# Pre-norm graph attention on one core: x in a ring of 18 tiles, masks in a ring of 4, all engine orders drawn up anew

## The chip, the cores and the metric

The kernel runs on one core of one Trainium2 chip. The metric is the device time of one execution in microseconds (us); every run is timed on its own, and the median of the runs counts. TensorE is called PE here, VectorE DVE, ScalarE ACT, GpSimd POOL and SyncE SP, as in the profile.

## What is computed

There are 32 batches of x, each 512 channels by 1024 nodes, in f32. Each batch is normalized over its nodes and cut at zero, and goes through one attention layer whose scores are a sum of one number per row and one per column; the result is added to x.

```python
h = jnp.maximum(_layernorm(x, axis=-1), 0.0)
q = jnp.einsum('c,bcn->bn', wq, h)
k = jnp.einsum('c,bcn->bn', wk, h)
scores = q[:, None, :] + k[:, :, None]
scores = jnp.where(scores > 0, scores, 0.01 * scores)
att = jax.nn.softmax(scores, axis=-1)
agg = jnp.einsum('bcn,bmn->bcm', h, att)
out = jnp.einsum('oc,bcm->bom', adj, agg) + bm[None, :, None]
x = x + jax.nn.relu(out)
```

## The kernel before

No score matrix is ever built. A score is positive or not depending on where -k falls among the sorted q, so the softmax sum of a row is a sum over the nodes before that place plus a sum over those after it. The kernel sorts the rows y = adj h by q, builds running sums of them, and looks up two of them for every node. For one batch, with nodes in 8 tiles of 128 (t = 0 to 7):

- `layer_stats`, `mean_and_var` (DVE) and `inverse_root` (POOL) give mean and scale; `normalize` and `h_hi` (ACT) and `h_lo` (DVE) write h as two f16 halves.
- `y_tile` (PE, 24 matmuls into psY) multiplies them with the weights, `y_row` (ACT) copies each tile out into `yst`. `q_spread` (PE) and `q_row` (ACT) put q of all nodes on every partition.
- `q_and_k` (DVE) takes the maximum of q, `weights` (ACT) the exponentials. `rank_of` (DVE, one per tile) counts each node's rank and `rank_index` makes it an index; `sign` (ACT) does the same for k, and `table_rows` (DVE) makes the indices of the lookups.
- `compare` (DVE) and `masks` (ACT) write masks, from which `seeds` (PE, two f32 matmuls per tile into psC) forms the sums at which each partition's running sums begin.
- `scatter` (POOL, 8 indirect DMAs) writes the rows of `yst` to `ysort` in DRAM in the order of their rank. `load_sorted` (SP, 4 DMAs) reads them back into `tb`. `weight_prefix` (POOL), `weight_seeds` (PE), `weight_seeds_out` (ACT) and `weight_columns` (POOL) do the running sums of the exponentials; `sum_before` and `sum_after` (DVE, 16 steps, each on the one before) those of the rows.
- `write_row0` and `write_table` (SP) store them as a table in DRAM. `gather` (POOL, 8 indirect DMAs) fetches for each node its row into `gat`.
- `denominators` (DVE), `second_scaled` (ACT) and `combined` (DVE) make the result of each tile; `back` (PE, 8 groups of 4 transposes into two banks of psT), `relu` (ACT) and `add` (DVE) turn it round and add it to x in `x_sb`; `store` (SP) writes x out and `load_x` fetches a later batch into its place.

Each engine has its order written out by hand: one loop over periods, in which steps of up to four batches stand. An engine waits at each step until its semaphores are there, and what stands behind waits too. Some waits that later parts speak of: `scatter(b)` waits for the ranks, for `weights(b)`, and for the sorted rows of batch b-1 to be loaded, as there is one `ysort`. `gather(b)` waits for the table, the lookup indices, and for all 8 `back` of batch b-1, which read `gat`. `back(b, g)` waits for `add` of the group two before it, for the four `combined` that it reads (even g: tiles 0 to 3; odd g: tiles 4 to 7). In both kernels the first `denominators` of a batch waits for gathers 0 to 3 and the second for gathers 4 to 7.

Before the change `x_sb` holds 4 whole batches, and `load_x(b, o)` waits for `store(b-4, o)` to land; `mask` and `later` have a place for each of the 8 tiles. The masks (`masks`) wait for `seeds` of the same tile of the batch before.

## Time and profile before

| | |
|---|---|
| median of 3 runs | 1859.79 us (1852.95 to 1860.08) |
| the profiled execution, its own time | 1865.32 us |
| its span in the profile | 1863.4 us |
| granted TensorE clock, mean | 0.868 of 2.4 GHz |
| busy: PE, DVE, ACT, POOL | 80%, 79%, 72%, 43% of the span |
| DMA | 543.48 MB, mean 292 GB/s |

Busy shares are means over the whole span. The span of the profile is 1.9 us below that execution's own time, and the execution is 5.5 us above the median of the three runs. Line numbers (L399) are those of the kernel before. A line of the timeline gives start, duration, engine, line and instruction, how many of them it merges (x4), and in brackets how long the engine had been idle and what ended that. A line of the chain of waits gives start, duration and the piece of work that the end of the program was traced back to; "issue" is time in which the engine waited for nothing that the profile shows.

### The profile page before, as it was taken

The page shows a single profiled execution, that of the slowest core. Times are in us where ns is not written, and L with a number is a line of the kernel's source. Part 1 is how long each engine was busy: PE and PEld are TensorE (multiplying, and loading weights), DVE is VectorE, ACT ScalarE, POOL GpSimd, SP SyncE. Part 2 cuts the span into 40 slices and gives each one's busy share as a digit, 9 for nine tenths or more (in the row PEclk, how much of TensorE's full clock was granted, in tenths as well). Part 3 has the DMA queues.
Part 4 walks back from the last instruction along what each step waited for, and adds up shares of the span by engine and source line. Part 5 has one row for each costly group of instructions (what it writes and reads, how often), then busy time and mean ns, then how long its engine had stood idle before and what let it go on. Part 6 is the DMA issues. An engine that isn't in the chain of part 4 may idle for free.

```text
span 1863.4 us, 27536 instructions
## 1 busy us (share of the span) xinstructions
PE 1488.0 (80%) x8592; PEld 1035.0 (56%) x8592; DVE 1469.8 (79%) x2747; ACT 1342.9 (72%) x2341; POOL 803.5 (43%) x1015
## 2 busy tenths in 40 slices
PE   1888788888888878879888878887788888778953
PEld 1655565565566555556555556655556655556622
DVE  4578788788888789878788878887988788877773
ACT  2568777677777768877777777776877677777753
POOL 1244444453445444445445434544444444433441
PEclk9988899788899888889888889988889988889975
DMA  5067788887887988877988778897778798877776
GB/s 214 30 237 262 302 299 326 318 309 285 308 304 294 340 315 300 304 293 286 342 319 319 284 292 308 300 358 303 274 298 307 273 361 310 295 274 290 268 299 262
DMA packets 150117, 543.48 MB, mean 292 GB/s; under 512 B 18098, under 2 KB 18098, under 8 KB 133588
## 3 DMA queue, kind: packets, MB, share of 16 engines
q1 hardware_dynamic: 90756, 338.27, 48.2%
q0 software_dynamic: 57344, 202.93, 29.6%
q8 instruction: 68, 1.11, 0.2%
q10 hardware_dynamic: 1872, 0.53, 0.2%
q14 instruction: 77, 0.63, 0.1%
HBM read 271.59 MB, written 270.08 MB: 291 GB/s over the span
## 4 chain that ended last, share of the span: by engine, by line
DMA 38%; POOL 23%; issue 17%; DVE 8%; PE 8%; ACT 3%; SPq 3%; POOLq 0%; ACTq 0%; DVEq 0%
DMA ysort<-yst,rank 12%; POOL gat L399 12%; DMA tab<-tb 12%; DMA tb<-ysort 9%; POOL ysort L388 6%; DMA out_dram<-x_sb 4%; PE psY L900 4%; DVE x_sb L712 3%; DVE tb L739 2%; DVE tb L728 2%; POOL wsum L361 2%; SPq L254 1%; PE psC L918 1%; ACT psT L522 1%; PE psT L940 1%
## 5 line engine op out<-in xcount | busy, mean ns | idle before, releaser
L900 PE MATMUL psY<-w_sb,h_sb 128*128 128x257 f16 x6144 | 711.6, 275 | 18.4 <-DVE h_sb L639 18.4
L900 PEld LDWEIGHTS psY<-w_sb,h_sb 128*128 128x128 f16 x6144 | 602.5, 98 | 176.0 <-issue 88.1
L918 PE MATMUL psC<-yst,mask 128*128 128x512 f32 x1024 | 527.6, 660 | 39.4 <-ACT mask L503 39.3
L388 POOL DMA_INDIRECT ysort<-yst,rank x256 | 270.9, 1058 | 373.4 <-DVE rank L678 295.3
L940 PE MATMUL psT<-ident,gat 128*128 128x128 f32 x1024 | 225.4, 374 | 198.3 <-DVE x_sb L712 173.6
L399 POOL DMA_INDIRECT gat<-tab,ri x256 | 289.7, 1132 | 167.8 <-issue 143.6
L918 PEld LDWEIGHTS psC<-yst,mask 128*128 128x128 f32 x1024 | 208.5, 216 | 271.7 <-issue 216.8
L661 DVE SCALAR_TENSOR_TENSOR junk_d<-qrow,yst,tie 128x1024 int8<-128x1024 f32 x256 | 316.5, 1282 | 0.0
L480 ACT ACTIVATE junk_a<-qrow,kcol,qk_scale 128x1024 int8<-128x1024 f32 x256 | 314.5, 1231 | 0.0
L940 PEld LDWEIGHTS psT<-ident,gat 128*128 128x128 f32 x1024 | 163.9, 193 | 251.7 <-issue 225.2
L508 ACT ACTIVATE gat<-gat,bco 128x512 f32<-128x512 f32 x256 | 172.7, 712 | 164.0 <-DVE bco L698 164.0
L516 ACT ACTIVATE yst<-psY 128x514 f32<-128x514 f32 x256 | 150.6, 588 | 148.3 <-PE psY L900 148.2
L712 DVE TENSOR_TENSOR x_sb<-psT,x_sb 128x512 f32<-128x512 f32 x256 | 170.7, 684 | 46.6 <-ACT psT L522 46.2
L522 ACT ACTIVATE psT<-psT,bias,out_scale 128x512 f32<-128x512 f32 x256 | 184.0, 739 | 21.0 <-PE psT L940 18.3
L624 DVE BATCH_NORM_STATS2 stats<-x_sb 128x6 f32<-128x512 f32 x256 | 163.2, 681 | 33.3 <-DMA x_sb<-in_x_dram 32.9
L639 DVE SCALAR_TENSOR_TENSOR h_sb<-xn,h_sb 128x1024 f16<-128x1024 f32 x128 | 153.5, 1221 | 32.4 <-ACT xn L439 26.4
L705 DVE SCALAR_TENSOR_TENSOR gat<-gat,aco 128x512 f32<-128x512 f32 x256 | 174.8, 745 | 2.1 <-ACT gat L508 2.1
L439 ACT ACTIVATE xn<-x_sb,shift,rstd 128x1024 f32<-128x1024 f32 x128 | 154.5, 1231 | 21.6 <-POOL shift L349 21.4
L728 DVE SCALAR_TENSOR_TENSOR tb<-tb 128x512 f32<-128x512 f32 x224 | 167.4, 747 | 2.3 <-DMA tb<-ysort 1.1
L739 DVE SCALAR_TENSOR_TENSOR tb<-tb 128x512 f32<-128x512 f32 x224 | 167.0, 745 | 0.0
L447 ACT ACTIVATE h_sb<-x_sb,shift,rstd 128x1024 f16<-128x1024 f32 x128 | 157.7, 1235 | 0.0
L333 POOL TENSOR_TENSOR var_eps<-mean_var,eps 128x4 f32<-128x4 f32 x32 | 6.3, 198 | 345.7 <-DVE mean_var L633 345.7
(87 smaller groups left out, 1050.0 us busy)
## 6 DMA issues: line engine op xcount, KB each, us to landing
tab<-tb SPq DMA_DIRECT2D x128, 1032.0 KB, 7.3
tb<-ysort SPq DMA_DIRECT2D x128, 516.0 KB, 5.9
x_sb<-in_x_dram SPq DMA_DIRECT2D x128, 512.0 KB, 6.9
out_dram<-x_sb SPq DMA_DIRECT2D x128, 512.0 KB, 8.3
ysort<-yst,rank POOLq DMA_INDIRECT x256, 8.7
gat<-tab,ri POOLq DMA_INDIRECT x256, 8.6
gat<-in_adj_dram SPq DMA_DIRECT2D x4, 256.0 KB, 8.7
tab<-row SPq DMA_DIRECT2D x32, 2.0 KB
```

The lines of the kernel that those rows point to most:

```text
L388: nc.gpsimd.indirect_dma_start(ysort, bass.IndirectOffsetOnAxis(ap=rank[:, t:t + 1], axis=0), yst[:, t, :], None).then_inc(s_scat[t], 16)
L399: nc.gpsimd.indirect_dma_start(gat[:, t, :], None, tab[b % 2], bass.IndirectOffsetOnAxis(ap=ri[:, b % 2, t:t + 1], axis=0))\
L480: nc.scalar.activation(junk_a[:, t % 2, :], qrow[:, :], ACT.Sign, bias=kcol[:, b % 2, t:t + 1], scale=qk_scale[:, 0:1], accum_out=ssum[:, ...
L522: nc.scalar.activation(psT[:, g % 2, :], psT[:, g % 2, :], ACT.Relu, bias=bias[:, o:o + 1], scale=out_scale[:, o:o + 1]).then_inc(s_relu, 1)
L661: nc.vector.scalar_tensor_tensor(junk_d[:, t % 2, :], qrow[:, :], yst[:, t, QC:QC + 1], tie[:, lo:lo + N], ALU.subtract, ALU.is_gt, accum_ ...
L705: nc.vector.scalar_tensor_tensor(gat[:, t, 1:O + 1], gat[:, t, 1:O + 1], aco[:, t:t + 1], gat[:, t, RW + 1:RW + O + 1], ALU.mult, ALU.add) ...
L712: nc.vector.tensor_tensor(xt, psT[:, g % 2, :], xt, ALU.add).then_inc(s_added, 1)
L728: nc.vector.scalar_tensor_tensor(s1, ys, u1, last, ALU.mult, ALU.add).then_inc(s_ch, 1)
L739: nc.vector.scalar_tensor_tensor(ys, ys, nu2, last, ALU.mult, ALU.add).then_inc(s_ch, 1)
L900: step = nc.tensor.matmul(psY[:, t % 2, j, 0:WB], h_sb[:, hp, c, t * P:(t + 1) * P], w_sb[:, wp, c, j * WB:(j + 1) * WB], start=(c == 0 an ...
L918: step = nc.tensor.matmul(psC[:, i, :], mask[:, t % MB, i, :], yst[:, t, 1:O + 1], start=(t == 0), stop=(t == NT - 1))
L940: step = nc.tensor.transpose(psT[:, g % 2, u * P:(u + 1) * P], gat[:, 4 * h + u, 1 + o * P:1 + (o + 1) * P], ident[:, :])
```

## The change

x is held by tiles: `x_sb` has 18 tiles of [128, 1024], tile o of batch b in place (4b + o) mod 18, and `load_x(b, o)` waits for the store of the tile 18 tiles earlier. `mask` and `later` have 4 places instead of 8, so `masks(b, t)` waits for `seeds` four tiles earlier and `compare(b, i)` for the mask two pairs earlier. `ones` and `minus_ones` move into memory of `gat` that only the preparation uses. The first batch's statistics come ahead of the preparation of the weights on DVE, its first two tiles of `normalize`, `h_hi` and `h_lo` ahead of the copies `w_hi` and `w_lo`, and its four x tiles ahead of the weights in SP's queue. No operation on the data is added or removed.

```diff
-    XS = 4
-    MB = NT
+    XT = 18
+    MB = 4
-        x_sb = sb("x_sb", [P, XS, CT, N], f32)
+        x_sb = sb("x_sb", [P, XT, N], f32)
-        later = sb("later", [P, NT, P], bf16)
+        later = sb("later", [P, MB, P], bf16)
+        def x_slot(b, o):
+            return (b * CT + o) % XT
             def load_x(b, o):
-                if b >= XS:
-                    sp.wait_ge(x_stored[o], 16 * (b - XS + 1))
+                if b * CT + o >= XT:
+                    old_b, old_o = divmod(b * CT + o - XT, CT)
+                    sp.wait_ge(x_stored[old_o], 16 * (old_b + 1))
...
+            def next_x(b, o):
+                if b * CT + o >= XT:
+                    load_x(b, o)
             for k in PERIODS:
+                if is_batch(k + 2):
+                    next_x(k + 2, 3)
+                if is_batch(k):
+                    for i in range(0, 4):
+                        load_sorted(k, i)
+                if is_batch(k - 2):
+                    for i in range(2, 4):
+                        store(k - 2, i)
+                if is_batch(k + 3):
+                    for i in range(0, 2):
+                        next_x(k + 3, i)
                 if is_batch(k):
                     write_row0(k)
-                    for i in range(0, 3):
+                    for i in range(0, 4):
                         write_table(k, i)
                 if is_batch(k - 1):
-                    store(k - 1, 0)
...
+                    for i in range(0, 2):
+                        store(k - 1, i)
+                if is_batch(k + 3):
+                    next_x(k + 3, 2)
...
             def masks(b, t):
-                if b >= 1:
-                    act.wait_ge(s_C, (b - 1) * NT + t + 1)
+                if b * NT + t >= MB:
+                    act.wait_ge(s_C, b * NT + t - MB + 1)
...
+            for o in range(2):
+                normalize(0, o)
+                h_hi(0, o)
             w_hi()
...
             def compare(b, i):
-                if b >= 1:
-                    dve.wait_ge(s_mask, (b - 1) * NT + 2 * i + 2)
+                if b * NT + 2 * i + 2 > MB:
+                    dve.wait_ge(s_mask, b * NT + 2 * i + 2 - MB)
...
+            for o in range(CT):
+                layer_stats(0, o)
+            mean_and_var(0)
             weights_prep()
...
+            for o in range(2):
+                h_lo(0, o)
+            w_lo()
```

Of the five orders, three places are shown in full.

**POOL, one period in the middle of the program.** L388 is `scatter`, L399 `gather` (L392 and L403 after the change). A scatter belongs to the batch behind the one that is gathered. Before:

```order
L388 DMA ysort<-yst,rank 1024x516 x2
L399 DMA gat<-tab,ri 128x1032 x8
L388 DMA ysort<-yst,rank 1024x516 x6
```

Now:

```order
L392 DMA ysort<-yst,rank 1024x516 x4
L403 DMA gat<-tab,ri 128x1032 x4
L392 DMA ysort<-yst,rank 1024x516
L403 DMA gat<-tab,ri 128x1032
L392 DMA ysort<-yst,rank 1024x516 x3
L403 DMA gat<-tab,ri 128x1032 x3
```

Between the first gather and the last scatter stand now five gathers and four scatters, where eight and six stood, and the last three gathers come behind the last scatter.

**PE, one period in the middle.** L900 is `y_tile` (24 each), L909 `q_spread`, L918 `seeds` (2 each), L928 and L929 `weight_seeds`, L940 `back` (4 each); in the changed kernel these are L959, L968, L977, L987, L988 and L999. Before:

```order
L909 MATMUL psY<-ident,yst 128x128 x4
L940 MATMUL psT<-ident,gat 128x128 x8
L909 MATMUL psY<-ident,yst 128x128 x4
L940 MATMUL psT<-ident,gat 128x128 x24
L918 MATMUL psC<-yst,mask 128x512 x4
L900 MATMUL psY<-w_sb,h_sb 128x257 x48
L918 MATMUL psC<-yst,mask 128x512 x2
```

Now:

```order
L959 MATMUL psY<-w_sb,h_sb 128x257 x168
L987 MATMUL psT<-wsums,before 128x1
L988 MATMUL psT<-wsums,not_before 128x1
L959 MATMUL psY<-w_sb,h_sb 128x257 x24
L999 MATMUL psT<-ident,gat 128x128 x4
L968 MATMUL psY<-ident,yst 128x128 x8
L999 MATMUL psT<-ident,gat 128x128 x20
L977 MATMUL psC<-yst,mask 128x512 x4
L999 MATMUL psT<-ident,gat 128x128 x8
L977 MATMUL psC<-yst,mask 128x512 x12
```

The last two groups of `back` stood ahead of all `seeds` and stand now behind the first two of them; the tiles of `y_tile` stood among the `seeds` and now all come behind; `weight_seeds` stands between `y_tile` 6 and 7.

**DVE, the running sums of one batch, now** (L753 and L764 are `sum_before` and `sum_after`, L730 is `combined` of the batch before, L737 `add`):

```order
L753 SCALAR_TENSOR_TENSOR tb<-tb,psC 128x512
L730 SCALAR_TENSOR_TENSOR gat<-gat,aco 128x512
L753 SCALAR_TENSOR_TENSOR tb<-tb 128x512
L764 SCALAR_TENSOR_TENSOR tb<-tb,psC 128x512
L753 SCALAR_TENSOR_TENSOR tb<-tb 128x512
L764 SCALAR_TENSOR_TENSOR tb<-tb 128x512
L753 SCALAR_TENSOR_TENSOR tb<-tb 128x512
L764 SCALAR_TENSOR_TENSOR tb<-tb 128x512
L730 SCALAR_TENSOR_TENSOR gat<-gat,aco 128x512
```

Before, all eight `combined` stood ahead of the first `sum_before`. Four of them now stand among the sums (two of these here), with the second `denominators`, which waits for gathers 4 to 7, ahead of the first sum; of the two `add` that stood near the end of the sums one is left ahead of `q_and_k`.

## Rows read from the trace of the kernel before

**Rows 1.** Busy time of the engines on the page: us, share of span, instructions.

```profile
PE 1488.0 (80%) x8592; PEld 1035.0 (56%) x8592; DVE 1469.8 (79%) x2747; ACT 1342.9 (72%) x2341; POOL 803.5 (43%) x1015
```

**Rows 2.** Chain of waits, one period from table write to table write.

```profile
940.09 7.97 DMA tab<-tb
...
950.37 1.16 POOL gat L399
...
969.10 7.16 DMA ysort<-yst,rank
976.40 4.00 DMA tb<-ysort
...
981.46 0.76 DVE tb L728
...
993.99 7.97 DMA tab<-tb
```

**Rows 3.** Timeline of DVE, L645, at two ends of the steady part, 28 periods apart.

```profile
167.88 0.22 DVE L645 TENSOR_SCALAR kcol<-yst,qk_scale 128x8 f32<-128x8 f32 x1
...
1717.39 0.22 DVE L645 TENSOR_SCALAR kcol<-yst,qk_scale 128x8 f32<-128x8 f32 x1
```

**Rows 4.** Timeline of PE, last `back`, first two `seeds`, last four `y_tile` of that period.

```profile
947.98 1.09 PE L940 MATMUL psT<-ident,gat 128*128 128x128 f32 x4 [0.65 <-DVE x_sb L712]
948.86 6.17 PE L918 MATMUL psC<-yst,mask 128*128 128x512 f32 x8
...
975.89 10.88 PE L900 MATMUL psY<-w_sb,h_sb 128*128 128x257 f16 x96
```

**Rows 5.** Timeline of DVE after `q_and_k` begins in that period, and its last sums.

```profile
942.47 1.27 DVE L661 SCALAR_TENSOR_TENSOR junk_d<-qrow,yst,tie 128x1024 int8<-128x1024 f32 x1
...
945.41 0.68 DVE L712 TENSOR_TENSOR x_sb<-psT,x_sb 128x512 f32<-128x512 f32 x1
...
982.91 0.74 DVE L739 SCALAR_TENSOR_TENSOR tb<-tb,psC 128x512 f32<-128x512 f32 x1
...
990.86 0.75 DVE L739 SCALAR_TENSOR_TENSOR tb<-tb 128x512 f32<-128x512 f32 x1
...
993.38 0.22 DVE L645 TENSOR_SCALAR kcol<-yst,qk_scale 128x8 f32<-128x8 f32 x1
```

**Rows 6.** Timeline of POOL, last gather and the scatter behind it.

```profile
960.73 1.18 POOL L399 DMA_INDIRECT gat<-tab,ri  x1 [0.31 <-issue]
962.22 1.00 POOL L388 DMA_INDIRECT ysort<-yst,rank  x1 [0.30 <-issue]
```

**Rows 7.** Busy by stretch; behind the engines the granted clock, DMA share, GB/s.

```profile
949.00:953.00 4.00, 4.00 (x6) 1.54 (x5) 3.59 (x6) 4.00 (x7) 2.12 (x2) 0.50 1.01 357
953.00:957.00 4.00, 4.00 (x24) 2.52 (x23) 3.96 (x7) 1.32 (x4) 3.29 (x3) 0.87 0.97 308
```

**Rows 8.** DMA rate in 40 equal slices of 1.35 us, 940 to 994 us.

```profile
GB/s 416 391 453 396 420 428 275 313 393 371 278 339 312 320 289 396 421 419 416 428 407 420 414 408 406 180 134 269 182 349 382 372 254 38 0 0 0 44 440 398
```

**Rows 9.** `denominators` behind the last gather: same period, and the program's last batch.

```profile
970.36 0.17 DVE L694 TENSOR_TENSOR d<-rcol,gat 128x4 f32<-128x4 f32 x1 [2.40 <-DMA gat<-tab,ri]
...
1838.27 0.94 POOL L399 DMA_INDIRECT gat<-tab,ri  x1 [0.30 <-issue]
...
1844.63 0.17 DVE L694 TENSOR_TENSOR d<-rcol,gat 128x4 f32<-128x4 f32 x1 [2.85 <-DMA gat<-tab,ri]
```

**Rows 10.** POOL's copy L361 in `weight_prefix`: min, median, max ns of 32.

```profile
L361 POOL COPY wsum<-tb x32: 201/703/4823, 106.4 to 1809.9; 128x16 f32<-128x16 f32 x32
```

**Rows 11.** Timeline of the opening, all engines.

```profile
16.68 1.28 DVE L758 TENSOR_REDUCE gat<-gat 128x1 f32<-128x512 f32 x2 [1.55 <-DMA gat<-in_L_gnn_wk_dram]
...
27.80 4.83 DVE L624 BATCH_NORM_STATS2 stats<-x_sb 128x6 f32<-128x512 f32 x8
...
43.42 2.36 ACT L439 ACTIVATE xn<-x_sb,shift,rstd 128x1024 f32<-128x1024 f32 x2
...
45.96 21.95 PE L900 MATMUL psY<-w_sb,h_sb 128*128 128x257 f16 x180 [0.79 <-DVE h_sb L639]
```

**Rows 12.** The last batch's last table write, on SP's queue.

```profile
1818.31 1.15 SPq L241 DMA_DIRECT2D tab<-tb  x1
```

More of the change, by code:

```diff
@@ L527, in _ @@
             for k in PERIODS:
-                if is_batch(k + 1):
-                    for t in range(0, 2):
-                        masks(k + 1, t)
-                if is_batch(k + 2):
+                if is_batch(k):
+                    y_row(k, 6)
+                if is_batch(k - 1):
+                    weight_seeds_out(k - 1)
+                    sign(k - 1, 7)
+                if is_batch(k - 2):
+                    second_scaled(k - 2, 7)
+                if is_batch(k):
+                    y_row(k, 7)
@@ L532, in _ @@
                     for t in range(2, 4):
-                        normalize(k + 2, t)
+                        masks(k, t)
+                if is_batch(k - 2):
+                    relu(k - 2, 6)
                 if is_batch(k - 1):
-                    for t in range(6, 8):
-                        relu(k - 1, t)
-                if is_batch(k + 1):
-                    for t in range(0, 2):
-                        sign(k + 1, t)
-                if is_batch(k + 2):
-                    y_row(k + 2, 0)
+                    r_exp(k - 1)
@@ L546, in _ @@
-                if is_batch(k + 2):
-                    y_row(k + 2, 1)
-                if is_batch(k + 1):
-                    masks(k + 1, 4)
-                    sign(k + 1, 2)
+                        later_normalize(k + 1, t)
                 if is_batch(k):
                     for t in range(0, 2):
-                        second_scaled(k, t)
-                if is_batch(k + 1):
-                    for t in range(5, 7):
-                        masks(k + 1, t)
+                        sign(k, t)
@@ L557, in _ @@
+                    first_row(k)
+                if is_batch(k - 1):
+                    for t in range(0, 2):
+                        second_scaled(k - 1, t)
+                if is_batch(k + 1):
+                    y_row(k + 1, 0)
+                if is_batch(k - 1):
+                    for t in range(2, 4):
+                        second_scaled(k - 1, t)
+                if is_batch(k + 1):
+                    y_row(k + 1, 1)
                 if is_batch(k):
                     for t in range(2, 5):
-                        second_scaled(k, t)
+                        sign(k, t)
@@ L560, in _ @@
                 if is_batch(k + 1):
-                    masks(k + 1, 7)
+                    y_row(k + 1, 2)
+                if is_batch(k - 1):
+                    second_scaled(k - 1, 4)
                 if is_batch(k):
-                    second_scaled(k, 5)
+                    sign(k, 5)
+                if is_batch(k + 1):
+                    for t in range(3, 5):
+                        y_row(k + 1, t)
+                if is_batch(k - 1):
+                    for t in range(5, 7):
+                        second_scaled(k - 1, t)
@@ L852, in _ @@
                 if is_batch(k - 3):
-                    add(k - 3, 0)
+                    combined(k - 3, 7)
                 if is_batch(k - 2):
@@ L860, in _ @@
                 if is_batch(k - 3):
-                    for i in range(2, 4):
-                        add(k - 3, i)
+                    add(k - 3, 1)
                 if is_batch(k - 1):
@@ L946, in _ @@
                 if is_batch(k):
-                    for t in range(6, 8):
-                        y_tile(k, t)
+                    y_tile(k, 6)
                 if is_batch(k - 1):
```

325 lines of the change are left out of this document (161 added, 164 removed).

## The prediction

> **What bounds the kernel now.** I read the page first. No engine is full: PE and DVE are busy 80% and 79% of the span [rows 1], so the time is set by waits. The chain of waits says which ones: it repeats once per batch, and the reader is to see one closed loop in it [rows 2]. The last table write starts at 940.1 and lands after 8.0 us; the first gather of POOL starts at 950.4; eight gathers and six scatters are issued one by one, the last scatter at 969.1; it lands 7.2 us later; the sorted rows are loaded at 976.4; the sums begin at 981.5; the next table write is at 994.0. That is 53.9 us, and this period is one of the good ones: the 28 periods between the two rows of L645 take 1549.5 us, 55.3 each [rows 3]. An edit that leaves these links as they are changes nothing; one that shortens POOL's piece between first gather and last scatter helps, if nothing else gets longer.
>
> I count from the start of `q_and_k`, 939.5 in this period (993.4 less the 53.9) [rows 5].
>
> **The change, part by part.**
>
> *The opening.* Statistics of the first batch stood behind the weights, at 27.8, and PE's unbroken stream of `y_tile` began at 46.0 [rows 11]. Now they come first, in a time in which DVE waits for wk until 16.7 anyway, and half of h is made while the weights are turned. Behind `w_hi`, which ends about 1 us before `w_lo` (27.8), are left two `h_hi` and two `normalize` on ACT at 1.2 us each [rows 11]; the stream needs the first three of them and one `h_lo`, as long again: 26.8 + 4 x 1.2 = 31.5, instead of 46.0. **-14 us**, once. Between 11 (x loads crowd the weights) and 15.
>
> *POOL's order, first part: when the first gather may start.* It needs the table, the indices, and the last `back` of the batch before, which reads `gat`. In this period that `back` starts at 948.0 and ends at 949.1, 9.6 us after the start of `q_and_k`, 1.3 us ahead of the gather [rows 2, 4]: the table (948.1 landed) and it come together. The new PE order puts two `seeds` ahead of the last two `back`. On DVE the way to the fourth `add` is: ranks began at +3.0 with two `add` ahead and begin at +2.4 with one; two ranks, index and `compare` took 2.9 (942.5 to 945.4); with two `add` of 0.6 that is +6.5 [rows 5]. PE starts the sixth `back` 0.2 later and frees itself 0.9 later, as at 948.0 to 948.9 [rows 4]: `seeds` at +7.6. Two `seeds` took 6.0 us (948.9 to 954.9) because the granted clock was 0.50, the 1.2 GHz level, from 949 to 953 after a stretch of a few transposes with waits between them, and rose in 953 to 957 (0.87) [rows 4, 7]. The stretch before `seeds` has the same kind of work now, so I take 6.0 again: +13.6. Two `back` at the full level, 0.65 each (half of the 1.1 at 948.0, and a wait): +14.9. POOL's start behind it: 1.3 at most [rows 2, 4], and I take 1.0, since the table is then long there: first gather at **+15.9, where it was +10.9**. 5 us lost. Four scatters stand ahead of it and end at about +12: free.
>
> *Second part: what lies between.* A gather takes 1.48 us from start to start (950.4 to 960.7 in seven), a scatter 1.38 (962.2 to 969.1 in five) [rows 2, 6]. Before, the last scatter started 18.7 us after the first gather. Now there are five gathers and three scatters between: 11.5. So the last scatter is at +27.4 (it was +29.6), and the last gather, now behind it, at 15.9 + 7 x 1.48 + 4 x 1.38 = **+31.8**.
>
> *Third part: what the sums wait for.* The sorted rows would let them begin about at +37. But in DVE's order the second `denominators` stands ahead of the first sum now, and it waits for the last gather. From its issue to `denominators` took 9.6 us in this period and 6.4 us at the end of the program, where nothing else moves [rows 9]. The trace doesn't show it beside the sorted load alone; these are the two ends, and I take 7.5: the DMA was full (380 to 430 GB/s) in this part before [rows 8], now three gathers, four sorted loads and one store meet there, and the rest of x has been moved into the empty slices at 984 to 992. Last gather at +39.3. `denominators` 0.8. Then 16 sums and, new among them, 4 `combined` of the same size, 0.66 each (982.9 to 990.9 in twelve) [rows 5]: 13.2. One `add` 0.6 and 0.1: **the next `q_and_k` at +54.0, where it was +53.9**.
>
> *PE's own loop.* From G, the last gather's landing, ACT must do `second_scaled` 4, `sign` 5 and `y_row` 3 before PE may do `y_tile` 5 to 7. That is 0.8 for `denominators`, 2.6 on ACT, 8.3 for three tiles (four took 10.9 [rows 4]), 0.5 for `weight_seeds` and 2.2 for the last `y_row` and the spreading of q: 14.4 us, against 14.7 on DVE. So it is just covered, and it becomes the bound if anything in it grows; the 2.6 and the 2.2 are estimates from instructions of 0.6 to 1.2 us.
>
> *What makes a period longer than its walk.* 55.3 less 53.9 is 1.4 us. Part is the table's landing, which no longer decides; part is POOL's copy L361, median 0.70 us but up to 4.8 [rows 10], which stays exposed. I take 1.0. So 55.0 against 55.3: 28 x -0.3 = **-8 us**.
>
> Here a rule of the Trainium skill is to be weighed. The rows first: the copy mostly takes 0.70 us though it runs among the sums of DVE, and 4.8 at the worst [rows 10]. The Trainium skill (SBUF — State Buffer, "SBUF: two separate sides") says that a DVE operation with two SBUF inputs and a POOL operation that reads SBUF exclude each other for a whole instruction. By that alone the copy would wait at most one step of 0.7 us, and the new chain of 20 steps would cost nothing more; the row's 4.8 us shows that it can be passed over for several steps, and the long case is a rival below.
>
> *The rings.* `masks` 4 to 7 wait for `seeds` four tiles back. With `seeds` 0 done at about +11 and mask 4 due at about +17, this costs nothing; the cover is 6 us. SP's waits for stores to land now stand ahead of the table writes: stores issued at about +35 land by +44, the writes are due at +50. The x tiles come a third of a period earlier than needed. Nothing, each.
>
> *The end.* Its transfers land unloaded, 6.4 us [rows 9]. From 1717.4 to the last table write at 1818.3 are 100.9 us [rows 3, 12]. By the sum above with 6.4 it is 52.9 + 52.4 = 105.3. **+4 us**.
>
> **The sum**: -14 - 8 + 4 = -18 us. Against the profiled execution, 1865.3 - 18 = 1847.3; that one is 5.5 above the median of the runs shown, so **1842 us**, 1.0% less.
>
> **The rivals.**
>
> *A, the last gathers land late (slower).* Three gathers and the sorted load are in flight together, and DVE's first sum waits for both. For it: 9.6 us when the DMA is full [rows 8, 9]. Against: less is queued. With 9.6 a period takes 2.1 us more, 28 x 2.1 = 59: 1901 us. It is slower than before by over 0.5% from a landing of about 8.5 us. The Trainium skill (DMA: Bandwidth & Descriptors, "Issuing engines are not separate DMA queues") speaks for it: DMAs of all issuing engines run on the same 16 engines and interleave, so a gather behind a scatter isn't out of the sorted load's way.
>
> *B, the clock stays up.* If the gap between the last `y_tile` and the first `seeds` is short enough for the granted clock to stay at 1.00, two `seeds` take 3.5 us (5 of the 6.0 us were at half clock, and halve) and every later link moves up 2.5: 28 x 2.5 = 70, 1772 us. For it: the gap is shorter than before. Against: 0.50 in 949 to 953 [rows 7].
>
> *C, the copy L361 held behind the longer chain.* `weight_seeds` now stands ahead of `y_tile` 7, and `combined` 7 behind it on ACT, so a held copy stops PE and DVE. At 4 us in each period, 28 x 4 = 112: 1954 us. Only a few of 32 are long [rows 10].
>
> *D, only the opening counts.* The loop keeps its 55.3 us and the gains and losses on POOL cancel: -14 + 4, 1850 us.
>
> **How the numbers follow.** Forecast 0.42 (its own range 1820 to 1865), A 0.22, B 0.17, C 0.07, D 0.12. The range takes in A and part of B and leaves out C: 1785 to 1905. A measurement can tell about 0.5% (9 us) from no change. Faster by more: 0.27 of the forecast, B, and 0.05 of D: 0.49. Within: 0.12, 0.06 of D, 0.02 of A: 0.20. Slower: 0.03, 0.20 of A, C, 0.01 of D: 0.31.
>
> **What would show it.** Right: the first gather 15 to 17 us after the start of `q_and_k`, the last scatter at 27 to 28, the second `denominators` ended by a gather's landing at 38 to 41 and directly followed by the first sum; PE's stream of `y_tile` begins at 31 to 33; two `seeds` in 6 us at a clock of 0.50. Wrong, if the sums wait for something else (sorted rows, `second_scaled`), if `q_and_k` waits for q (then PE's loop is the bound), if SP's table writes come late, or if the clock is 1.00 at the first `seeds`.

## The result, and the profile after

The changed kernel took **1768.78 us** (median of 4 runs, 1753.14 to 1775.88), the kernel before 1859.93 us beside it. The ratio is 0.9506, 95% interval 0.9438 to 0.9574: 4.9% faster. The forecast was 1842, so the sign was right and the size five times too small; 1768.78 lies outside the range. The profiled execution took 1767.02 us with a span of 1765.1, against 1863.4 before.

The page of the changed kernel, busy time and the chain of waits by engine and by line (only the engines' row answers to [rows 1]):

```profile
PE 1438.6 (82%) x8592; PEld 1008.2 (57%) x8592; DVE 1467.9 (83%) x2747; ACT 1350.2 (76%) x2341; POOL 798.7 (45%) x1015
...
PE 27%; POOL 20%; issue 19%; DMA 17%; DVE 10%; ACT 5%; POOLq 0%; SPq 0%; ACTq 0%; DVEq 0%
```

DVE, ACT and POOL do the same work in the same time; only PE's busy time is 49 us less: it does the same 8592 matmuls, but at a mean granted clock of 0.893 instead of 0.868. The chain now lies on PE for 27% of the span and on the DMA for 17%.

Timeline of the changed kernel: PE's stream of `y_tile` in the opening (it answers to [rows 11]), and DVE's L669, the start of `q_and_k`, at both ends of 28 periods (it answers to [rows 3]):

```profile
30.91 3.41 PE L959 MATMUL psY<-w_sb,h_sb 128*128 128x257 f16 x15 [0.93 <-DVE h_sb L663]
...
149.56 0.22 DVE L669 TENSOR_SCALAR kcol<-yst,qk_scale 128x8 f32<-128x8 f32 x1
...
1618.89 0.22 DVE L669 TENSOR_SCALAR kcol<-yst,qk_scale 128x8 f32<-128x8 f32 x1
```

This splits the gain. 28 periods take 1469.3 us, 52.48 each, where they took 55.34: **-80.2**. Everything ahead of them is 18.3 us shorter (149.56 against 167.88): 15.1 of it is the opening and the rest is already the shorter period. What follows them takes 146.2 us to the end of the span, where it took 146.0. Sum -98.3, the difference of the spans.

One period of the changed kernel, from 833.84 on (PE, then POOL, then DVE; these answer to [rows 4], [rows 6] and [rows 5, 9]):

```profile
839.86 2.02 PE L999 MATMUL psT<-ident,gat 128*128 128x128 f32 x8 [1.92 <-DVE x_sb L737]
841.67 4.39 PE L977 MATMUL psC<-yst,mask 128*128 128x512 f32 x8
845.90 1.03 PE L999 MATMUL psT<-ident,gat 128*128 128x128 f32 x8
...
847.74 1.02 POOL L403 DMA_INDIRECT gat<-tab,ri  x1 [0.76 <-PE psT L999]
...
858.59 0.96 POOL L392 DMA_INDIRECT ysort<-yst,rank  x1 [0.30 <-issue]
...
862.40 1.37 POOL L403 DMA_INDIRECT gat<-tab,ri  x1 [0.30 <-issue]
...
869.85 0.17 DVE L719 TENSOR_TENSOR d<-rcol,gat 128x4 f32<-128x4 f32 x1 [2.83 <-DMA gat<-tab,ri]
...
870.64 0.75 DVE L753 SCALAR_TENSOR_TENSOR tb<-tb,psC 128x512 f32<-128x512 f32 x1
...
885.08 0.22 DVE L669 TENSOR_SCALAR kcol<-yst,qk_scale 128x8 f32<-128x8 f32 x1
```

The reader sees the predicted chain link by link: two `seeds` from +7.8, two `back` behind them (+12.1), the first gather 0.8 us behind their end and released by PE, the last scatter at +24.8, the last gather at +28.6, the second `denominators` ended by that gather's landing at +36.0 and followed at once (0.8 us) by the first sum, the next `q_and_k` at +51.2. This period is one of the short ones; the medians over 25 periods are in the table below. The windows of the same kernel over the two `seeds` (us, the engines' busy time, then granted clock, DMA share, GB/s; they answer to [rows 7]):

```profile
841.67:843.67 2.00, 2.00 (x4) 0.86 (x4) 1.97 (x7) 2.00 (x5) 1.70 (x2) 0.60 0.99 403
843.67:845.67 2.00, 2.00 (x6) 0.90 (x5) 2.00 (x4) 1.42 (x3) 1.42 (x2) 1.00 1.04 396
```

The clock is at 1.00, the 2.4 GHz level, 2 us after the first `seeds`; in the period of the prediction it was 0.50 for the first 4 us.

The waits of the changed kernel (us in total, times, longest):

```profile
DVE d L719 <- DMA gat<-tab,ri: 199.5, 63, 10.0
...
PE psY L959 <- ACT yst L527: 86.6, 32, 4.9
POOL gat L403 <- issue: 71.2, 230, 0.7
...
POOL gat L403 <- PE psT L999: 46.9, 26, 13.4
...
PE psT L987 <- POOL wsums L376: 26.8, 3, 20.2
```

### The profile page after: what moved, and what is told of

Its sections match the earlier page's. It is cut to its first block, busy times and chain, and to the rows that moved or that the text cites. A ratio compares the mean times of both kernels' runs of the same rounds, so it can differ in the third digit from the quotient of the medians.

```text
span 1765.1 us, 27537 instructions
## 1 busy us (share of the span) xinstructions
PE 1438.6 (82%) x8592; PEld 1008.2 (57%) x8592; DVE 1467.9 (83%) x2747; ACT 1350.2 (76%) x2341; POOL 798.7 (45%) x1015
## 4 chain that ended last, share of the span: by engine, by line
PE 27%; POOL 20%; issue 19%; DMA 17%; DVE 10%; ACT 5%; POOLq 0%; SPq 0%; ACTq 0%; DVEq 0%
PE psY L959 16%; DMA gat<-tab,ri 11%; POOL gat L403 11%; POOL ysort L392 8%; PE psC L977 7%; PE psT L999 4%; DVE junk_d L685 2%; DMA tb<-ysort 2%; DMA ysort<-yst,rank 2%; ACT junk_a L491 2%; DVE qmax L672 1%; ACT yst L527 1%; DVE tb L753 1%; DVE x_sb L737 1%; DVE tb L764 1%
## 5 line engine op out<-in xcount | busy, mean ns | idle before, releaser
L959 PE MATMUL psY<-w_sb,h_sb 128*128 128x257 f16 x6144 | 744.7, 284 | 90.7 <-ACT yst L527 86.6
L959 PEld LDWEIGHTS psY<-w_sb,h_sb 128*128 128x128 f16 x6144 | 619.1, 102 | 222.8 <-ACT yst L527 95.6
L977 PE MATMUL psC<-yst,mask 128*128 128x512 f32 x1024 | 492.4, 637 | 12.4 <-ACT mask L514 12.4
L392 POOL DMA_INDIRECT ysort<-yst,rank x256 | 292.9, 1144 | 398.2 <-DVE rank L703 334.9
L977 PEld LDWEIGHTS psC<-yst,mask 128*128 128x128 f32 x1024 | 207.9, 209 | 255.5 <-issue 244.2
L403 POOL DMA_INDIRECT gat<-tab,ri x256 | 276.7, 1081 | 118.1 <-issue 71.2
L999 PE MATMUL psT<-ident,gat 128*128 128x128 f32 x1024 | 190.0, 330 | 171.0 <-DVE x_sb L737 143.0
L999 PEld LDWEIGHTS psT<-ident,gat 128*128 128x128 f32 x1024 | 140.3, 168 | 221.9 <-issue 190.8
L533 ACT ACTIVATE psT<-psT,bias,out_scale 128x512 f32<-128x512 f32 x256 | 188.9, 749 | 33.1 <-PE psT L999 31.1
L730 DVE SCALAR_TENSOR_TENSOR gat<-gat,aco 128x512 f32<-128x512 f32 x256 | 188.7, 740 | 10.3 <-ACT gat L519 9.0
L737 DVE TENSOR_TENSOR x_sb<-psT,x_sb 128x512 f32<-128x512 f32 x256 | 173.1, 686 | 19.6 <-ACT psT L533 18.9
L719 DVE TENSOR_TENSOR d<-rcol,gat 128x4 f32<-128x4 f32 x64 | 10.6, 166 | 199.5 <-DMA gat<-tab,ri 199.5
L753 DVE SCALAR_TENSOR_TENSOR tb<-tb 128x512 f32<-128x512 f32 x224 | 167.5, 748 | 0.2 <-DMA tb<-ysort 0.2
L764 DVE SCALAR_TENSOR_TENSOR tb<-tb 128x512 f32<-128x512 f32 x224 | 167.5, 748 | 0.0
L450 ACT ACTIVATE xn<-x_sb,shift,rstd 128x1024 f32<-128x1024 f32 x128 | 154.4, 1231 | 10.8 <-POOL shift L353 10.8
```

The costliest lines, as they stand in the source:

```text
L392: nc.gpsimd.indirect_dma_start(ysort, bass.IndirectOffsetOnAxis(ap=rank[:, t:t + 1], axis=0), yst[:, t, :], None).then_inc(s_scat[t], 16)
L403: nc.gpsimd.indirect_dma_start(gat[:, t, :], None, tab[b % 2], bass.IndirectOffsetOnAxis(ap=ri[:, b % 2, t:t + 1], axis=0))\
L533: nc.scalar.activation(psT[:, g % 2, :], psT[:, g % 2, :], ACT.Relu, bias=bias[:, o:o + 1], scale=out_scale[:, o:o + 1]).then_inc(s_relu, 1)
L730: nc.vector.scalar_tensor_tensor(gat[:, t, 1:O + 1], gat[:, t, 1:O + 1], aco[:, t:t + 1], gat[:, t, RW + 1:RW + O + 1], ALU.mult, ALU.add) ...
L737: nc.vector.tensor_tensor(xt, psT[:, g % 2, :], xt, ALU.add).then_inc(s_added, 1)
L753: nc.vector.scalar_tensor_tensor(s1, ys, u1, last, ALU.mult, ALU.add).then_inc(s_ch, 1)
```

## The experiments

All ratios are to the kernel before, run on the same chip beside each. The other columns are starts of the work named, in us from the start of `q_and_k`, worked out from the timeline of the profiled execution: medians over 25 periods, the fourth to the twenty-eighth. The last column is the mean of 28 periods from the second start of `q_and_k` to the thirtieth, one earlier than the 28 of [rows 3]; hence 55.2 here and 55.34 there.

| kernel | us | ratio (95% interval) | first seeds | last back | first gather | last scatter | last gather | 2nd denominators | first sum | period |
|---|---|---|---|---|---|---|---|---|---|---|
| before | 1859.9 | 1 | 9.4 | 8.5 | 11.4 | 29.6 | 21.7 | 32.3 | 42.2 | 55.2 |
| changed | 1768.8 | 0.951 (0.944-0.957) | 7.8 | 12.6 | 14.0 | 25.7 | 29.5 | 37.0 | 37.9 | 52.4 |
| changed, run again | 1762.4 | 0.950 (0.945-0.954) | 7.8 | 12.6 | 14.0 | 25.7 | 29.6 | 37.1 | 37.9 | 52.3 |
| opening only | 1842.7 | 0.989 (0.985-0.994) | 9.4 | 8.5 | 11.4 | 29.8 | 21.7 | 32.3 | 42.7 | 55.1 |
| POOL's order only | 2027.2 | 1.089 (1.084-1.094) | 9.4 | 8.5 | 11.4 | 27.3 | 31.4 | 38.8 | 46.4 | 60.3 |
| SP's order only | 2191.3 | 1.179 (1.171-1.186) | 9.4 | 8.5 | 10.4 | 28.8 | 20.6 | 27.6 | 53.3 | 66.5 |
| gathers first | 1952.9 | 1.048 (1.042-1.054) | 7.8 | 13.4 | 14.8 | 30.1 | 24.8 | 32.6 | 38.5 | 58.0 |
| gathers first, copy first | 1931.4 | 1.037 (1.032-1.042) | 7.4 | 12.8 | 14.2 | 29.5 | 24.4 | 32.1 | 43.8 | 57.8 |
| backs first | 1734.0 | 0.933 (0.929-0.938) | 11.8 | 10.9 | 13.2 | 24.8 | 28.6 | 35.4 | 36.8 | 51.3 |
| scaled later | 1757.5 | 0.945 (0.939-0.952) | 7.4 | 12.5 | 13.9 | 25.7 | 29.5 | 37.3 | 38.1 | 52.2 |
| denominators later | 1864.3 | 1.002 (0.999-1.005) | 7.8 | 12.5 | 13.9 | 24.8 | 29.0 | 39.8 | 36.8 | 55.5 |
| both later | 1746.7 | 0.939 (0.933-0.945) | 7.4 | 12.5 | 14.0 | 25.7 | 29.5 | 40.0 | 37.2 | 51.9 |
| backs first, scaled later | 1768.8 | 0.950 (0.946-0.955) | 11.7 | 10.8 | 13.1 | 24.1 | 28.0 | 35.5 | 36.9 | 52.5 |
| backs first, both later | 1730.9 | 0.930 (0.925-0.934) | 12.1 | 11.2 | 13.4 | 25.0 | 28.8 | 39.1 | 36.2 | 51.3 |
| one seeds first | 1735.2 | 0.935 (0.932-0.938) | 7.8 | 10.9 | 13.4 | 24.7 | 28.5 | 36.0 | 36.9 | 51.5 |
| one seeds first, both later | 1717.6 | 0.927 (0.925-0.930) | 7.4 | 10.9 | 13.1 | 24.3 | 28.3 | 38.8 | 36.0 | 50.7 |
| filler | 1809.9 | 0.972 (0.967-0.977) | 9.4 | 13.3 | 14.7 | 26.3 | 30.2 | 38.4 | 39.2 | 54.1 |

**The parts alone, on the kernel before.** First the opening: x ahead of adj in SP's queue, and on DVE and ACT

```diff
+            for o in range(CT):
+                layer_stats(0, o)
+            mean_and_var(0)
             weights_prep()
...
+            for o in range(2):
+                normalize(0, o)
+                h_hi(0, o)
             w_hi()
```

> The kernel before with nothing changed but its opening: x loaded ahead of adj, statistics and half of h of the first batch ahead of the weights' preparation. Theory (the opening is worth its own 15 us, once, and the rest of the gain is the period's 2.9 us times 28): 1860 - 15 = 1845 us, ratio 0.992, with the period as before at 55.3. Rival (an earlier start also lets later transfers meet less): below 1835 us.

It gave 1842.66 us, 19 us less with an interval of 11 to 28, and its period is as before. Its stream of `y_tile` begins at 30.9 too. So the opening is worth its own 15 us, within that interval, and nothing of the shorter period comes from it.

POOL's order alone:

```diff
-                    for i in range(0, 8):
+                    for i in range(0, 5):
                         gather(k, i)
                 if is_batch(k + 1):
                     for i in range(2, 8):
                         scatter(k + 1, i)
+                if is_batch(k):
+                    for i in range(5, 8):
+                        gather(k, i)
```

> The kernel before with nothing changed but POOL's order: gathers 5 to 7 stand behind scatters 2 to 7. Theory (the four sums wait for what comes last, and with DVE's old order that is now the second denominators' gathers, some 8 transfers later): last scatter 4.4 us earlier, last gather 9 us later; net slower, period near 57.5, 1920 us. Rival (POOL's order alone is what pays, since the sorted rows come 4.4 us earlier): period 52 to 53, 1770 to 1790 us.

2027.24 us, slower than expected even by the theory. The last scatter does come 2.3 us earlier (4.4 were expected), but the old order of DVE has `denominators`, six `combined` and the next batch's statistics between the last gather and the first sum, and that is at +46.4 instead of +42.2. DVE's wait for gathers (us in total, times, longest) was 176.3 us in the kernel before:

```profile
DVE d L697 <- DMA gat<-tab,ri: 387.6, 64, 11.8
```

SP's order alone, with the rings as before (stores and x loads of two tiles each instead of four in a row, the four table writes together):

```diff
+                if is_batch(k - 2):
+                    for i in range(2, 4):
+                        store(k - 2, i)
+                if is_batch(k + 2):
+                    for i in range(2, 4):
+                        next_x(k + 2, i)
```

> The kernel before with nothing changed but SP's order (rings unchanged): half of the stores and x loads stand behind the sorted loads, the other half behind the table writes, and the four table writes stand together. Theory (the gathers were slow because stores and x loads ran beside them; the new places spread them): the gathers land 1 us earlier, the table write 0 to 1 us earlier, period 54 to 55, 1820 to 1860 us. Rival (the DMA's share is all that matters): half of the period's gain, 1810 us. Rival on the other side (a table write now waits behind a store's landing): above 1870 us.

2191.25 us, far beyond every case named. The waits of DVE (us in total, times, longest) say why:

```profile
DVE stats L622 <- DMA x_sb<-in_x_dram: 505.1, 28, 19.4
```

With a ring of four batches the x load waits for a store that now stands just ahead of it, and the statistics wait for the x load, 18 us in each period. This run doesn't tell what SP's order gives once x is there in time. Neither POOL's nor SP's order pays alone. The orders of DVE, ACT and PE and the ring of 18 tiles were not run alone, so which of them the gain needs is shown only where one was undone in the changed kernel.

**POOL's order undone in the changed kernel.** All eight gathers ahead of scatters 4 to 7:

```diff
-                    for i in range(0, 4):
+                    for i in range(0, 8):
                         gather(k, i)
                 if is_batch(k + 1):
-                    scatter(k + 1, 4)
...
+                    for i in range(4, 8):
+                        scatter(k + 1, i)
-                if is_batch(k):
-                    for i in range(5, 8):
-                        gather(k, i)
```

> The changed kernel with one thing undone: all eight gathers ahead of scatters 4 to 7. Theory (the time from POOL's first gather to the sorted rows sets the period): three gathers by 1.33 us put the last scatter 4 us later, the sorted rows then end the sums' wait instead of the last gather; last scatter at +28.8 plus 7.5 = the sums at +37.5 instead of +36.8, and with the sorted load's own time behind it +40: period 53 to 55, 1785 to 1850 us. Rival (PE's loop is the bound and POOL's order is covered): 1769 us as the changed kernel, ratio to it within 0.5%.

1952.88 us, 184 us slower than the changed kernel, where the theory's upper end was 81 slower. The last scatter is 4.4 us later as expected, and the first sum only 0.6 later; yet from there to the next `q_and_k` 20.1 us go by instead of 14.5. The timeline of this kernel from the first sum on (DVE, POOL, PE) shows where they are:

```profile
1118.80 0.75 DVE L746 SCALAR_TENSOR_TENSOR tb<-tb,psC 128x512 f32<-128x512 f32 x1 [6.69 <-DMA tb<-ysort]
...
1124.10 0.75 DVE L723 SCALAR_TENSOR_TENSOR gat<-gat,aco 128x512 f32<-128x512 f32 x1
...
1130.06 0.75 DVE L757 SCALAR_TENSOR_TENSOR tb<-tb 128x512 f32<-128x512 f32 x1
1134.93 0.75 DVE L723 SCALAR_TENSOR_TENSOR gat<-gat,aco 128x512 f32<-128x512 f32 x1 [4.12 <-ACT gat L512]
...
1124.13 6.74 POOL L365 COPY wsum<-tb 128x16 f32<-128x16 f32 x1 [10.78 <-DMA tb<-ysort]
...
1131.80 0.59 PE L980 MATMUL psT<-wsums,before 128*128 128x1 f32 x2 [9.98 <-POOL wsums L376]
```

The copy of `weight_prefix` needs all four sorted loads, the first sum only the first. It starts 5.3 us behind that sum, in the middle of a run of DVE steps 0.66 us apart, and ends 6.74 us later, when the run stops. PE waits 10.0 us for it at `weight_seeds`, ACT behind PE, and DVE's last `combined` behind ACT. This is what the prediction's rival C described, with its whole train of waits, but in a kernel with another order on POOL. The copy's own rows (min, median, max ns), this kernel and then the changed one:

```profile
L365 POOL COPY wsum<-tb x32: 228/6024/6736, 85.2 to 1878.9; 128x16 f32<-128x16 f32 x32
```

```profile
L365 POOL COPY wsum<-tb x32: 243/574/6356, 84.7 to 1713.1; 128x16 f32<-128x16 f32 x32
```

What differs is how far DVE has got. From the timelines comes, for the 32 copies of each kernel, the time from the first sum to the copy's start. In the changed kernel it is 2.9 to 4.9 us in 30 of them and 5.2 in one, none of which took over 0.8, and 5.7 in the one that took 6.36. In this one it is 5.3 or more in 29, of which 23 took 5.3 to 6.7; none of the three that began earlier was long. Each of these 24 held copies ended 0.06 us behind the end of DVE's last step ahead of a pause.

The copy starts so late in DVE's run for two reasons. In "gathers first" the four sorted loads land over 5.9 us (medians: the first at +38.4, the last at +44.3), in the changed kernel over 4.2 (+37.2 and +41.4). And in the changed kernel the late gather holds the first sum back until +37.9, 0.7 us behind the first load. So that gather works as a guard, but for 0.7 us only; most of the difference is the spread of the loads.

The Trainium skill (SBUF — State Buffer, "SBUF: two separate sides") has a DVE instruction with two SBUF inputs and a POOL instruction that reads SBUF exclude each other for the whole instruction. The traces agree that they collide, but one instruction is 0.7 us and the copy was passed over by some ten of them in a row; why only late ones is not settled. Nor is 5.3 a number of its own: in the changed kernel run again one copy that began at 5.1 was held, and in "one seeds first, both later", where DVE pauses for the second `denominators` among the sums, nine began at 5.3 or later and none was.

A full guard, put on that kernel as a wait for the copy's end:

```diff
                     dve.wait_ge(s_r0, b + 1)
+                    dve.wait_ge(s_ws, 4 * b + 1)
                     last = psC[:, 0, :]
```

> The kernel with all eight gathers ahead of scatters 4 to 7 (1953 us; POOL's copy L365 lasts over 4 us in 23 of 32 periods there, PE waits 9.98 us behind it in one of them) with one wait added: DVE's first sum waits until POOL's copy is done. Theory (the sums hold the copy, and the late gather in the changed kernel worked as this guard): all copies under 1 us, the sums start 3 to 4 us later but nothing waits behind the copy: period 54 to 56, 1810 to 1870 us. Rival (the later scatters alone cost it, the long copy is covered): no gain, 1950 us or, with the later sums, 1980 us.

1931.41 us: all copies take 0.2 us now, but the sums start 5.3 us later, and 22 us of 184 come back. Neither theory's numbers were met. What remains, 5.4 us per period, is the first sum at +43.8 against +37.9. The fourth sorted load lands at +43.3 here (median) and at +41.4 in the changed kernel, 1.9 us earlier, and there DVE need not wait for it. So **POOL's order is worth 5.5 us per period in the changed kernel**, and it isn't only that the last scatter comes 4.4 us earlier: the last sorted load comes 2 to 3 us earlier, and the rest is the copy held there, or DVE's wait for the fourth load here. No run separates these.

**PE's order undone.** The last two `back` ahead of the first `seeds`:

```diff
-                    for t in range(1, 6):
+                    for t in range(1, 8):
                         back(k - 2, t)
                         turned += 1
```

> The changed kernel with one thing undone: the last two back stand ahead of the first two seeds again. Theory of the prediction (the last back releases the first gather, and every later link moves with it): first gather 1 to 3 us earlier, 1740 to 1760 us. Rival (PE's own sequence of seeds, y_tile and the wait for y_row sets the period as much as POOL): the seeds begin later by the time that DVE's last add takes to come, 2 to 4 us, and the period grows by 1 to 3 us, 1800 to 1850 us; the clock at the first seeds is then 0.50 for longer.

1734.03 us, 2% faster than the changed kernel and below the 1740 to 1760 of the theory, whose direction holds; the rival about PE's sequence falls. The `seeds` begin 4 us later, and nothing waits for that. But the gather moves up by only 0.8 us (1 to 3 were expected) though the last `back` starts 1.6 us earlier and ends 1.2 us earlier. PE and POOL of this kernel:

```profile
1134.29 1.94 PE L999 MATMUL psT<-ident,gat 128*128 128x128 f32 x8 [2.30 <-DVE x_sb L737]
...
1131.17 1.80 POOL L392 DMA_INDIRECT ysort<-yst,rank  x1 [7.11 <-DVE rank L703]
...
1135.81 1.29 POOL L392 DMA_INDIRECT ysort<-yst,rank  x1 [0.30 <-issue]
1137.41 0.98 POOL L403 DMA_INDIRECT gat<-tab,ri  x1 [0.30 <-issue]
```

The back is done at 1136.2, and POOL is still at its fourth scatter. From that scatter POOL goes on to the gather with its usual 0.3 us between, in 26 of 28 periods, so here its own scatters set the first gather: the next bound behind PE.

One `seeds` ahead of the backs instead of two (`seeds(k, 0)`, `back` 6 and 7, `seeds(k, 1)` on):

> The changed kernel with one seeds instead of two ahead of the last two back. Theory (PE's back releases the first gather in the changed kernel, POOL's own scatters in the one with the backs first, so anything between gets both gains): first gather at +13.1, first seeds at +7.8 as in the changed kernel, period 51 or less, 1715 to 1735 us. Rival (the two back then wait for DVE's adds with PE idle between, so nothing is won over two seeds): 1750 to 1770 us.

1735.23 us, as with the backs first and 1.6% under the changed kernel beside it. It doesn't get both gains: the first gather is at +13.4, again 0.3 us behind the fourth scatter, and the last gather and the sums stand where the backs first have them.

**DVE's and ACT's order behind the last gather.** The prediction had two loops there, 14.4 us through PE and 14.7 on DVE. The second scaling of tile 4 behind `y_row` 3 takes ACT's work out of PE's way:

```diff
-                if is_batch(k - 1):
-                    second_scaled(k - 1, 4)
                 if is_batch(k):
                     sign(k, 5)
                 if is_batch(k + 1):
-                    for t in range(3, 5):
-                        y_row(k + 1, t)
+                    y_row(k + 1, 3)
+                if is_batch(k - 1):
+                    second_scaled(k - 1, 4)
```

> The changed kernel, ACT's second_scaled 4 moved behind y_row 3, so that PE's y_tile 5 no longer waits behind it (it waits 2.7 us in each period now, with the clock at 0.50 there). If PE's loop bounds the period: up to 2 us less per period, 1710 to 1730 us. If DVE's chain of last gather, denominators, sums and add bounds it: at most 0.6 less, or combined 4 comes later and it is 1765 to 1775 us.

1757.51 us; its interval holds the changed kernel's. PE's two waits (us in total, times, longest), which were 86.6 and 26.8:

```profile
PE psT L988 <- POOL wsums L376: 81.2, 31, 19.3
...
PE psY L960 <- ACT yst L527: 7.4, 6, 2.9
```

PE waits 79 us less at one place and 54 us more at the next. So shortening PE's loop alone doesn't shorten the period. The other edit lets the sums wait for the sorted rows alone:

```diff
                     combined(k - 3, 3)
-                    denominators(k - 3, 1)
...
                     sum_after(k - 2, 1)
+                if is_batch(k - 3):
+                    denominators(k - 3, 1)
```

> The changed kernel, DVE's second denominators and combined 4 moved behind the first four sums, so that the sums wait for the sorted rows only. If the last gather's landing ahead of the sums bounds the period (the prediction's third part): about 1.8 us less per period, 1715 to 1735 us. If PE's loop behind second_scaled 4 bounds it: no gain or a loss, 1765 to 1800 us, since second_scaled 4 is now 2.6 us later.

1864.34 us: all that the change had won is gone. The first sum is 1.1 us earlier, but `denominators` end 2.8 us later, `second_scaled` 4 of ACT waits for them, and PE behind it:

```profile
PE psY L961 <- ACT yst L527: 173.7, 30, 7.8
```

So PE's loop does become the bound once it is 3 us longer, as the two near-equal sums said. Both edits together:

> Both of the last two edits together. If each loop covers the other (they are nearly equal, 14.4 and 14.7 us behind the last gather), only both together give the full gain: period 49.5 to 50.5, 1705 to 1735 us, better than either alone. If they are independent of the bound, 1765 to 1775 us.

1746.72 us. Together they give about 1.1% where the second alone costs 5.4%: so far the theory holds. Against the first alone they are 0.6% faster, with intervals that overlap, and the period of 51.9 is over the expected 50.5.

> The changed kernel with both the last two back ahead of the first seeds (alone: 1734 us, period 51.3) and second_scaled 4 behind y_row 3 (alone: 1757 us, period 52.2). If the two gains add: period 51.0, 1723 us. If the first has already uncovered another chain (PE's seeds to DVE's sums): 1730 to 1740 us, no gain.

1768.75 us, outside both expected cases: the gain of the backs is lost. DVE's wait for the scaled tile 4, now late for `combined` 4 (20.5 us in all with the backs first):

```profile
DVE gat L731 <- ACT gat L519: 59.1, 30, 4.3
```

That is 39 us more over the program, beside 35 us lost. With the `denominators` later as well, `combined` 4 is not due so early:

> The changed kernel with the backs ahead of the seeds, second_scaled 4 behind y_row 3, and the second denominators behind four sums. If the gains add (-35 and -22 us): period 50.5, about 1712 us. Rival: POOL's copy now meets a running chain of sums, since no gather holds the first sum back: copies of over 4 us in some periods, 1740 us or more.

1730.93 us, the same as the backs alone and not the 1712 of added gains; no copy was long, so the rival there fell too. And with one `seeds` first:

> The same with second_scaled 4 behind y_row 3 and the second denominators behind four sums (in the changed kernel these two together gave -22 us, with the backs first nothing over the backs alone: 1731 against 1734). If PE's loop and DVE's chain behind the last gather are what is left: 1700 to 1725 us. If POOL's 16 DMAs in a row are: as the kernel with one seeds, within 0.5%.

**1717.55 us, ratio 0.927 (0.925 to 0.930)**: the best of all, 2.4% under the changed kernel beside it, and about 1% under the one that has only the `seeds` moved. So POOL's sixteen DMAs in a row were not all that was left there.

**The clock at the first `seeds`.** Four transposes more behind each of `back` 1 to 5, into a PSUM bank that the `seeds` overwrite:

```diff
                         back(k - 2, t)
                         turned += 1
+                        if is_batch(k):
+                            filler(k)
```

> The changed kernel with four more 128x128 transposes behind each of back 1 to 5 of PE, whose results are overwritten, to keep PE busier in the gap ahead of the first seeds. If the clock at the seeds follows from what PE did just before: granted clock near 1.00 in the first 2 us of the seeds (0.57 mean in the changed kernel), the two seeds in 3.5 instead of 4.5 us, first gather 1 us earlier less what the transposes cost, 1740 to 1769 us. If not, the clock stays as it is, and the added work (0.5 us each at half clock, waits of 1.4 us beside it) costs 0 to 1 us per period: 1769 to 1800 us.

The mean granted clock over the first 2 us of `seeds` (28 periods) is 0.81, where it is 0.55 in the changed kernel and 0.50 in the kernel before. From the first `seeds` to the instruction behind the second, PE takes 3.9 us instead of 4.7. One such stretch of this kernel, behind a `seeds` that begins at 918.9:

```profile
919.00:921.00 2.00, 2.00 (x6) 0.93 (x6) 2.00 (x6) 1.54 (x4) 1.70 (x2) 0.99 0.92 352
```

So the clock there does follow from what PE did just before: only that was changed, and `y_tile` even end a little further ahead (11.3 us instead of 10.0). But the filler delays the first `seeds` by 1.6 us and the period grows by 1.6: 1809.88 us. The first half of the theory holds, its gain does not, and the second theory's 0 to 1 us per period was too low.

> The changed kernel itself, unedited, as the control beside the other two: 1769 us, ratio 0.951, and 52.4 us per period. If its ratio is off by over 0.5%, the differences of 1% between experiments of different calls can't be relied on.

The changed kernel again gave 0.9497 (0.9453 to 0.9541), against 0.9506 at first, so ratios taken beside different runs of the kernel before can be compared; differences of 1% and more are read here.

## Why the prediction was wrong

**Right.** The chain was named right, and the change works on it as described: PE's last `back` releases the first gather, POOL's order sets the last gather, its landing releases `denominators`, and the sums follow at once. The numbers, predicted and measured as means over the 28 periods of [rows 3]: `seeds` at +7.6 and +7.7; last gather to `denominators` 7.5 and 7.5; from there to the next `q_and_k` 15.7 with the strays, and 15.5. The stream of `y_tile` begins at 31.5 and 30.9. The new rings and SP's waits cost nothing: ACT's masks wait for PE 1.2 us in the whole program, and the last table write starts 0.2 us ahead of `q_and_k` (median), where it started 0.6 behind. But of the places named as signs of being right none was met: first gather at +14.3 (15 to 17), last scatter +25.6 (27 to 28), `denominators` +37.0 (38 to 41), stream 30.9 (31 to 33), two `seeds` 4.7 us (6).

**The step that failed: "Two `seeds` took 6.0 us ... I take 6.0 again"**, and the first gather with it, at +15.9. The 6.0 us were read off one period, from the first `seeds` to the instruction behind the second (948.86 to 954.86; the row itself says 6.17 [rows 4]). That period was at the slow end: over 28 periods of the kernel before, the same stretch has a mean of 5.3 us, and in the changed kernel 4.7. So 0.7 of the 1.3 us lay in the choice of the row. The other 0.6 is the clock, which rises earlier: its mean over the third and fourth us of the `seeds` is 0.82 instead of 0.67. The two `back` and POOL's start behind them were taken 0.3 and 0.2 us too long, the start of `seeds` 0.1 too early. So the first gather starts at +14.3 on the mean instead of +15.9: 1.6 us per period.

Why the clock rises earlier is shown in part. `y_tile` end 9.7 us (median) ahead of the first `seeds` now and ended 16.8 us ahead before, and the filler shows that work just ahead raises the clock. But the shorter gap isn't enough. In "gathers first" it is 9.7 us too, and two `seeds` take 5.1 us with a clock of 0.65 in their third and fourth us, as in the kernel before. There the last `y_tile` come behind the long wait for the copy and run at half clock themselves; one such stretch, and the two `seeds` that follow it:

```profile
1133.00:1137.00 4.00, 4.00 (x21) 2.79 (x19) 1.42 (x2) 1.90 (x5) 0.37 (x2) 0.50 0.64 265
...
1147.62 5.42 PE L970 MATMUL psC<-yst,mask 128*128 128x512 f32 x8
```

Over the last 4 us of `y_tile` the clock is 0.57 on the mean there, and 0.99 in the changed kernel.

The second miss is POOL's spacing. From first to last gather went 15.1 us, not 7 x 1.48 + 4 x 1.38 = 15.9: 0.7 us. The strays behind the last gather were 0.2 less than taken. Together 2.5 us, 55.0 against 52.5, and over 28 periods about 71 us: the steady part came out at -80 instead of -8. That is most of the 80 us between 1847.3, forecast for the profiled execution, and 1767.0. The three add up to the whole miss of the period; it was a difference of two large sums, 55.0 and 55.3, and parts of the first were read off single rows.

"Four scatters ... end at about +12: free" was also too early, by 1.1 us. They end at +13.1, as the last `back` does (+13.2, medians), and that is why moving the `back` forward won only 0.8 us at the first gather.

The opening was 1 us better than taken, and its effect on the first two periods was left out (-3); the end cost 0 instead of +4.

**The rivals.** B had the right place, but its 1772 us comes this near to 1768.78 by luck. Its 2.5 us per period were to come from the `seeds` alone at a clock of 1.00. Measured, the `seeds` gave 1.3 against the 6.0 and 0.6 against the kernel before, the rest came from POOL's spacing and small terms, and the clock doesn't stay up (0.55 at the first `seeds`); it comes back sooner. A fell: from the last gather to `denominators` are 7.5 us. The Trainium skill (DMA: Bandwidth & Descriptors, "Issuing engines are not separate DMA queues") has the DMAs of all engines interleave on the same 16, which spoke for A; the rows show less of it than before, since the gathers as a whole land in 6.0 us (median) where they took 8.6. What moved them apart was not tried by itself. C fell for the changed kernel, where one copy of 32 is long. In "gathers first" its mechanism is there, in 23 of 32 periods; that this kernel's 1952.88 us are near the 1954 worked out is chance, as its sorted rows come later too. D fell: the opening alone gives 19 us of 91.

## What to carry to other kernels

A term of the sum that comes again in every period should be the mean over all periods (over them the first gather has a median of 14.0 and a mean of 14.3), and where it hangs on the granted clock its two ends belong in the range: an error of 1.3 us here was worth 36 us. Where two chains behind a common start are nearly as long, an edit to one alone wins nothing or loses much (1757 and 1864 us), and the same edits together win. When you move work ahead of a shared point, ask how far it then runs ahead of its neighbours: where DVE's sums began 5.3 us and more ahead of POOL's copy, most copies were held until DVE paused. But a guard has its price too: the wait that freed every copy gave back only 22 us of 184.

## What was not expected of the hardware

A POOL copy of 128x16 that takes 0.2 to 0.8 us was held up to 6.98 us beside DVE steps with two SBUF inputs at 0.66 us from start to start, until DVE paused; others began beside the same steps and were let in at once. It isn't this copy alone: in "backs first" the first operation of `weight_columns` on POOL, of 128x8 elements, took 3.9 us (median), where it took 1.7 in the changed kernel and 0.3 in the kernel before; one from 1119.72 to 1123.90 ended as DVE's last sum did (1123.83). POOL's gathers, which the prediction took at 1.48 us from start to start, have a median of 1.26 in the kernel before and 1.28 in the changed one; single ones of up to 2.3 raise the means to 1.44 and 1.35, and what causes those was not tried. And PE's clock at the first `seeds` was a matter of degree over the periods: in the kernel with the filler 0.50 to 1.00 in the first 2 us, for the same program in the same run, and 0.50 to 0.68 in the changed kernel.
